# Cross keys loaded in two pieces: 5120 of 6404 keys of four pairs during the own attention, the rest after it

## The chip, the cores and the metric

The kernel runs on the 8 cores of one Trainium2 chip. Every core runs the same program and produces 128 of the 1024 output rows; no core waits for another. The time is that of the slowest core, in device microseconds, and a run's figure is the median of several executions. Engines of a core are named as in the profile: PE (TensorE, matrix products; PEld is its weight load), DVE (VectorE), ACT (ScalarE), POOL (GpSimd) and SP (SyncE, which here only issues DMAs). Each engine runs its own list of instructions in order and waits on counters (semaphores) that other engines and DMAs raise.

## The reference

Two transformer blocks on x (1024 tokens of 128 features), with a context of 6404 rows of 128 features and a conditioning vector. Three attentions with 16 heads of 8 features stand in a row:

```python
h = layer_norm(x) * (1 + scale_msa) + shift_msa            # block L0
q, k, v = split(h @ qkv_w + qkv_b)
x = x + (mha(q, k, v) @ self_o_w + self_o_b) * gate_msa     # "own": 1024 keys
q = layer_norm(x, norm2_g, norm2_b) @ q_w + q_b
k, v = split(context @ kv_w + kv_b)
x = x + mha(q, k, v) @ cross_o_w + cross_o_b                # "cross": 6404 keys
x = x + mlp(x) * gate_mlp
# block L1
q = ada_ln(x, cond) @ Wq + bq
k, v = split(ada_ln(context, cond) @ Wkv + bkv)
x = x + mha(q, k, v) @ Wp + bp                              # "last": 6404 keys
```

mha is softmax(q k^T / sqrt(8)) v for each head.

## The kernel before

**Stages.** The kernel computes the three attentions `own`, `cross` and `last` one after the other. Each core makes the keys and values of all 1024 or 6404 rows itself and attends with its 128 queries. Work on keys is done in chunks of 512 rows: 2 for own, 13 each for cross and last (the thirteenth has 260 rows). The 16 heads are taken as 8 pairs.

**Keys through memory.** A chunk's keys come out of PE (L911) to ACT, are split into three bf16 parts, and are stored to a DRAM tensor (`own_k_parts`, `cross_k_parts`, `last_k_parts`). The first seven cross chunks (0 to 6, `EARLY`) are made before the own attention and split by DVE. The other six (7 to 12) are made beside the own attention and split by POOL (L454 to L458). All cross chunks are stored by POOL's own DMA queue (L466); `stored(c)` is the semaphore that counts a store, one for every fourth chunk (`STORES`).

**The ring.** SP then loads the keys of one pair into one of four ring slots (`keys0` to `keys3`, 128 partitions by 51*128 = 6528 columns), with `load_pair` (L349 to L363): six DMAs to a pair, each 16 partitions by all keys. Slot rows that hold no parts are filled with ones by POOL (L423, L443 to L445), because the maximum of each query is added to the scores through them; the 124 columns beyond 6404 are filled with zeros. Own keys lie in columns 0 to 1023, cross and last keys in columns 0 to 6403. Pair number n over all attentions takes slot n modulo 4, and from the fifth pair on `load_pair` waits until the old pair of that slot has been scored (L351 to L354).

**Order of SP's queue around the change.** The program's order is the order of the DMAs: keys of own pairs 0 to 3; `load_nat` for the first two last chunks; own pairs 4 to 7, each after the own scores of the pair four earlier (L379); then a wait for the fills of POOL (L382) and `wait_keys(CROSS)` (L383), which waits for the last four cross chunks to be stored; then cross pairs 0 to 3 (L384); then two more `load_nat` (L386), which bring rows 1024 to 2047 of the context for the last attention; then a list of stores and loads with due times (L389 to L394).

**What an attention does.** For each pair PE multiplies queries with keys to find the maximum of each query (`event`, L946 to L968; for pair 0 with two chunks at a time), DVE reduces them (L747), cuts the maximum into three parts, PE transposes them and DVE copies them into the queries (L740, L741). Then PE makes the scores (`scores`, L981), ACT takes the exponential (L557) and PE sums the values (L997). The maxima of the next pair run between the scores of this one. In `event`, PE waits for the pair's keys before its first product (L961). Between these, a table (`BESIDE`) puts pieces of the chunks of the last attention: from the first batch of the cross attention on DVE takes row statistics of a chunk's `nat` rows (L654), each waiting for `nat_loaded` (L685).

**POOL's order.** Fills; roots of the own rows; fills for the context (L441 to L445); for each cross chunk the split, if it is one of the last six, and the store; two roots; then a wait for the cross values, ones for the last values, and the root of the cross token (L473).

Of the kernel before, what the change touches and what calls it, by code (L numbers as in the profile page):

```python
# [53 lines left out]
BEHIND = {"own": 3, "cross": 5, "last": 5}  # L54
STORES = 4
EARLY = 7
HEAD = 2
HEAD_AT = 4

# [22 lines left out]
class Attention:  # L82
# [9 lines left out]
    def __init__(self, index, name, keys, extra, ramp):  # L92
        self.index, self.name, self.keys = index, name, keys
        self.tiles = -(-keys // P)
        self.per_pair = -(-self.tiles // TILES)
        self.batches = PAIRS * self.per_pair
        self.chunks = -(-keys // CHUNK)
        self.events = []
        for p in range(PAIRS + 1):
            behind = 0 if p == 1 else BEHIND[name]  # L100
            wide = 2 if p == 0 else 1
            chunks = [("chunk", p, list(range(c, min(c + wide, self.chunks))), half)
                      for c in range(0, self.chunks, wide) for half in range(2)] if p < PAIRS else []
            turn = [("turn", p - 1, None, None)] if p else []
            self.events += chunks[:behind] + turn + chunks[behind:]
        self.turn_at = [self.events.index(("turn", p, None, None)) for p in range(PAIRS)]
        self.extra, self.ramp = extra, ramp

    def batch_tiles(self, g):
        b = g % self.per_pair  # L110
# [30 lines left out]
def block_program(nc, a, out):  # L141
# [52 lines left out]
    with ExitStack() as ctx:  # L194
# [128 lines left out]
        @block.sync  # L323
        def _(sp):
            sp.dma_start(cols[:, :], a["cols"]).then_inc(sem("cols_loaded"), 16)
            sp.dma_start(nat[:, :, :, :], a["x_all"].rearrange("p (c t) n -> p c t n", c=2)).then_inc(sem("x_all_loaded"), 16)
            sp.dma_start(w[:, 0:W_EARLY, :], a["w"][:, 0:W_EARLY, :]).then_inc(sem("w_early_loaded"), 16)
            sp.dma_start(x[:, :], a["x_own"]).then_inc(sem("x_loaded"), 16)
            sp.dma_start(wide[:, :, :], a["rows"].partition_broadcast(P)).then_inc(sem("wide_loaded"), 16)
            sp.dma_start(place32, a["place"]).then_inc(sem("place_loaded"), 16)  # L330
            for k in range(len(CTX_LOADS) - 1):
                r = slice(CHUNK * CTX_LOADS[k], min(CHUNK * CTX_LOADS[k + 1], CTX))
                sp.dma_start(ctx_t[:, r], a["ctx_t"][:, r]).then_inc(sem(f"ctx_t_loaded{k}"), 16)

            def load_nat(c):

                sp.wait_ge(sem("normalised"), normed_before(c) - 1)
                s = sem(f"nat_loaded{c.index % 2}")
                sp.dma_start(nat[:, c.index % 2, 0:c.full, :],
                             a["ctx"][:, c.first // P:c.first // P + c.full, :]).then_inc(s, 16)  # L340
                if c.rows % P:
                    sp.dma_start(nat[0:c.rows % P, c.index % 2, c.full, :], a["ctx_rest"]).then_inc(s, 16)

            def store_keys(c):
                sp.wait_ge(*split_done(c))
                sp.dma_start(k_dram[c.at.name][:, :, c.first:c.first + c.rows].rearrange("j f n -> f j n"),
                             kp[:, c.index % STORES, :, 0:c.rows]).then_inc(stored(c)[0], 16)

            def load_pair(at, p):  # L349
                n = PAIRS * at.index + p  # L350
                if n >= SLOTS:  # L351

                    old = ATT[(n - SLOTS) // PAIRS]
                    sp.wait_ge(sem(f"{old.name}_scored"), ((n - SLOTS) % PAIRS + 1) * old.per_pair)  # L354
                for half in range(2):
                    h = 2 * p + half
                    first = HALF * half + PARTS
                    rows = k_dram[at.name].rearrange("j (d h) n -> (j d) h n", h=HEADS)
                    for s in RUNS:
                        sp.dma_start(ring[n % SLOTS][first:first + 2 * DH, 0:at.keys],  # L360
                                     rows[s * DH:(s + 2) * DH, h, :]
                                     ).then_inc(sem(f"pair_loaded{n % SLOTS}"), 16)
                        first += 2 * DH  # L363

            def wait_keys(at):
                for c in chunks[at.name][-STORES:]:
                    sp.wait_ge(*stored(c))

            sp.dma_start(w[:, W_EARLY:, :], a["w"][:, W_EARLY:, :]).then_inc(sem("w_loaded"), 16)
            for c in chunks["own"]:  # L370
                store_keys(c)

            sp.wait_ge(sem("token_rows"), SLOTS + 1)
            wait_keys(OWN)
            for p in range(SLOTS):
                load_pair(OWN, p)
            for c in chunks["last"][:HEAD]:
                load_nat(c)
            for p in range(SLOTS, PAIRS):  # L379
                load_pair(OWN, p)  # L380

            sp.wait_ge(sem("context_rows"), 2 * SLOTS + 2)  # L382
            wait_keys(CROSS)  # L383
            for p in range(SLOTS):  # L384
                load_pair(CROSS, p)
            for c in chunks["last"][HEAD:2 * HEAD]:  # L386
                load_nat(c)

            todo = [(STEP * k + NORM_AT + TILES, load_nat, (c,)) for k, c in enumerate(chunks["last"][2 * HEAD:])]  # L389
            todo += [(0, store_keys, (c,)) for c in chunks["last"][:HEAD]]  # L390
            todo += [(STEP * k + KEYS_AT + TILES + 1, store_keys, (c,)) for k, c in enumerate(chunks["last"][HEAD:])]
            todo += [(CROSS.per_pair * (p + 1), load_pair, (CROSS, p + SLOTS)) for p in range(PAIRS - SLOTS)]
            for _, load, what in sorted(todo, key=lambda t: t[0]):
                load(*what)  # L394
            wait_keys(LAST)
            for p in range(PAIRS):
                load_pair(LAST, p)
            sp.wait_ge(sem("last_tokens"), 1)
            sp.dma_start(out, y[:, :]).then_inc(sem("out_stored"), 16)
            sp.wait_ge(sem("out_stored"), 16)  # L400
# [3 lines left out]
        def _(pool):  # L404
# [16 lines left out]
            fill(place[:, :, :, :], 0.0, "place_zeroed")  # L421
            fill(queries["own"][:, :, :], 0.0, "token_rows")
            for r in ring:  # L423
                fill(r[:, 0:TOKENS], TWO_ONES, "token_rows")

            rooted = 0

# [13 lines left out]
            for at in (CROSS, LAST):  # L441
                fill(queries[at.name][:, :, :], 0.0, "context_rows")
            for r in ring:  # L443
                fill(r[:, CTX:], 0.0, "context_rows")
                fill(r[:, TOKENS:CTX], TWO_ONES, "context_rows")  # L445
            step = 0

            def split(c):
# [19 lines left out]
            for c in chunks["last"][:HEAD]:  # L468
                root(c.index % 2, len(c.tiles))

            pool.wait_ge(sem("valued"), chunks["cross"][-1].index + 1)
            ones_and_zeros(pool, LAST, 5)
            root(TOKEN_SLOT, 1)  # L473
# [11 lines left out]
        def _(act):  # L485
# [50 lines left out]
            def queries_in(at):  # L536


                act.wait_ge(*((sem("token_rows"), SLOTS + 1) if at is OWN else (sem("context_rows"), 2 * SLOTS + 2)))
                for n, pairs in enumerate(PLACED):  # L540
                    act.wait_ge(sem(f"{at.name}_q_rows"), n + 1)
                    bank, k = place_of(pairs[0])
# [343 lines left out]
        def _(pe):  # L886
# [59 lines left out]
            def event(at, e):  # L946
# [12 lines left out]
                n = PAIRS * at.index + p  # L959
                if chunks[0] == 0 and half == 0:  # L960
                    pe.wait_ge(sem(f"pair_loaded{n % SLOTS}"), 16 * 6 * (n // SLOTS + 1))  # L961

                    pe.wait_ge(sem(f"{at.name}_q_placed"), 1 + PLACED.index(next(g for g in PLACED if p in g)))
                for k, c in enumerate(chunks):
                    c0, width = c * CHUNK, at.chunk_width(c)
                    last = nc.tensor.matmul(ps[:, bank + k, 0:width], queries[at.name][:, p, half * P:(half + 1) * P],  # L966
                                            ring[n % SLOTS][:, c0:c0 + width], start=True, stop=True)
                last.then_inc(sem(f"{at.name}_max_scored"), 1)  # L968

            def scores(at, g):  # L970
                p = g // at.per_pair
                if g % at.per_pair == 0:

                    pe.wait_ge(sem(f"{at.name}_max_free"), at.turn_at[p] + 1)
                if g >= 2:

                    pe.wait_ge(sem(f"{at.name}_exps"), g - 1)
                keys = ring[(PAIRS * at.index + p) % SLOTS]
                for n, t in enumerate(at.batch_tiles(g)):
                    for half in range(2):  # L980
                        last = nc.tensor.matmul(ps[:, S_BANK + 2 * (g % 2) + half, n * P:(n + 1) * P],  # L981
                                                keys[:, t * P:(t + 1) * P],
                                                queries[at.name][:, p, half * P:(half + 1) * P],
                                                start=True, stop=True)
                last.then_inc(sem(f"{at.name}_scored"), 1)
# [174 lines left out]
```

## Time and profile before

| | |
|---|---|
| median of 3 executions | 541.99 us (541.94 to 568.93) |
| profiled execution | 538.64 us |
| its slowest core, the one profiled | core 5, span 536.8 us |
| spans of the 8 cores | 523.9 to 536.8 us |
| PE busy | 453.6 us (84%) |
| DVE busy | 398.5 us (74%) |
| ACT busy | 310.0 us (58%) |
| POOL busy | 99.8 us (19%) |
| DMA | 42.56 MB, mean 79 GB/s |
| hardware queue (SP's), share of 16 engines | 37.1% |
| software queue (POOL's) | 3.6% |

The profiled execution's own time is 538.64 us, 1.8 us more than the span of its slowest core; the median of the other executions lies 3.35 us above it. Busy shares are means over the whole span. All times in the rows are microseconds from the start of that span on core 5.

### The profile page before, as it was taken

To read this page: it belongs to the slowest core of one execution; us is meant where nothing else is said; L and a number is where in the kernel's file an instruction comes from. 1 tells how busy PE (TensorE), PEld (TensorE's weight loads), DVE (VectorE), ACT (ScalarE), POOL (GpSimd) and SP (SyncE) were. 2 spreads that over 40 slices of the span, in tenths; PEclk is the share of its full clock that TensorE was granted. 3 is DMA by queue.
4 is the path that set the end of the run, shared out by engine and by line. 5 is a ranking of instruction groups with operands and counts; after the bars stand their busy time and mean duration, and the time that the engine had idled before them with its cause. 6 is when DMAs were issued, how large, how long until landed. Compare 5 with 4: busy or idle time off the path is not lost.

```text
span 536.8 us, 11123 instructions; the slowest of 8 cores (523.9 to 536.8 us)
## 1 busy us (share of the span) xinstructions
PE 453.6 (84%) x4526; PEld 233.4 (43%) x4526; DVE 398.5 (74%) x904; ACT 310.0 (58%) x390; POOL 99.8 (19%) x122
## 2 busy tenths in 40 slices
PE   1296599838499999999999997476999999999996
PEld 1264245414244545554545553323444544444443
DVE  5946879549689898899899821287988898898800
ACT  1276166614346766767767687122566666666674
POOL 6802155602200222222222120000000000000000
PEclk9997599959999999999999999577999999999998
DMA  7828533199906144707111007990062362300000
GB/s 177 318 73 160 131 68 110 48 141 137 187 2 109 55 93 100 125 19 141 51 51 40 31 32 106 138 137 4 1 93 47 47 94 47 49 1 1 2 1 6
DMA packets 15674, 42.56 MB, mean 79 GB/s; under 512 B 3284, under 2 KB 9432, under 8 KB 13960
## 3 DMA queue, kind: packets, MB, share of 16 engines
q1 hardware_dynamic: 14216, 36.94, 37.1%
q0 software_dynamic: 1408, 4.92, 3.6%
q8 instruction: 36, 0.59, 0.5%
q14 instruction: 14, 0.11, 0.1%
HBM read 31.16 MB, written 10.69 MB: 78 GB/s over the span
## 4 chain that ended last, share of the span: by engine, by line
PE 62%; DVE 20%; DMA 9%; issue 4%; ACT 3%; SPq 2%; POOL 0%; POOLq 0%; ACTq 0%
PE ps L997 20%; PE ps L966 17%; PE ps L981 15%; DVE max_part L747 10%; DMA nat<-in_ctx 5%; PE ps L911 4%; DVE xh L676 3%; DMA cross_k_parts<-kp 2%; PE ps L921 2%; SPq L360 2%; DMA x<-in_x_own 2%; PE ps L893 1%; DVE max_parts L766 1%; PE ps L1008 1%; PE ps L942 1%
## 5 line engine op out<-in xcount | busy, mean ns | idle before, releaser
L747 DVE TENSOR_REDUCE max_part<-ps 128x1 f32<-128x512 f32 (+2 forms) x422 | 286.0, 700 | 41.6 <-PE ps L966 37.6
L557 ACT ACTIVATE probs<-ps 128x1024 f32<-128x1024 f32 (+1 forms) x224 | 226.0, 1010 | 134.6 <-PE ps L981 133.5
L966 PE MATMUL ps<-keys,cross_queries 128*128 128x512 bf16 (+1 forms) x208 | 77.7, 388 | 11.8 <-DVE max_part L747 7.5
L966 PE MATMUL ps<-keys,last_queries 128*128 128x512 bf16 (+1 forms) x208 | 78.4, 390 | 7.5 <-DVE max_part L747 5.1
L997 PE MATMUL ps<-probs,cross_values 128*17 128x256 f32 x816 | 65.8, 388 | 0.4 <-ACT probs L557 0.2
L997 PE MATMUL ps<-probs,last_values 128*17 128x256 f32 x816 | 65.3, 386 | 0.7 <-ACT sums L562 0.4
L981 PE MATMUL ps<-last_queries,keys 128*128 128x128 bf16 x816 | 63.6, 221 | 0.5 <-DVE last_queries L741 0.5
L981 PE MATMUL ps<-cross_queries,keys 128*128 128x128 bf16 x816 | 63.2, 220 | 0.2 <-DVE cross_queries L741 0.2
L981 PEld LDWEIGHTS ps<-last_queries,keys 128*128 128x128 bf16 x816 | 53.2, 99 | 17.6 <-issue 8.1
L981 PEld LDWEIGHTS ps<-cross_queries,keys 128*128 128x128 bf16 x816 | 52.8, 98 | 17.2 <-issue 7.0
L966 PEld LDWEIGHTS ps<-keys,cross_queries 128*128 128x128 bf16 x208 | 19.9, 98 | 57.6 <-DVE max_part L747 36.7
L966 PEld LDWEIGHTS ps<-keys,last_queries 128*128 128x128 bf16 x208 | 19.7, 98 | 52.4 <-DVE max_part L747 43.8
L433 POOL TENSOR_TENSOR rstd<-mv,minus_half 128x4 f32<-128x4 f32 (+2 forms) x19 | 17.4, 918 | 127.2 <-DVE mv L667 127.1
L781 DVE TENSOR_REDUCE num<-ps 128x16 f32<-128x64 f32 x24 | 4.2, 215 | 46.2 <-PE ps L1008 46.1
L676 DVE TENSOR_SCALAR xh<-nat,mv,rstd 128x128 f32<-128x128 f32 (+1 forms) x59 | 36.9, 852 | 0.1
L454 POOL TENSOR_TENSOR kr<-kf,kp 128x512 f32<-128x512 f32 (+1 forms) x19 | 21.0, 1105 | 84.0 <-ACT kp L508 84.0
L500 ACT ACTIVATE kf<-ps,cols 128x512 f32<-128x512 f32 (+1 forms) x28 | 18.9, 674 | 16.1 <-PE ps L911 15.5
L997 PEld LDWEIGHTS ps<-probs,cross_values 128*17 128x17 f32 x816 | 14.0, 95 | 29.8 <-issue 18.8
L997 PEld LDWEIGHTS ps<-probs,last_values 128*17 128x17 f32 x816 | 13.8, 95 | 25.3 <-issue 21.7
L508 ACT ACTIVATE kp<-ps,cols 128x512 bf16<-128x512 f32 (+1 forms) x28 | 18.8, 671 | 5.6 <-DMA cross_k_parts<-kp 5.6
L458 POOL TENSOR_TENSOR kp<-kr,kp 128x512 bf16<-128x512 f32 (+1 forms) x19 | 21.1, 1110 | 1.5
L654 DVE BATCH_NORM_STATS2 stats<-nat 128x6 f32<-128x128 f32 (+1 forms) x59 | 16.2, 284 | 6.7 <-DMA nat<-in_ctx 4.3
(127 smaller groups left out, 409.4 us busy)
## 6 DMA issues: line engine op xcount, KB each, us to landing
keys<-cross_k_parts SPq DMA_DIRECT2D x48, 200.1 KB, 8.7
keys<-last_k_parts SPq DMA_DIRECT2D x48, 200.1 KB, 8.5
cross_k_parts<-kp POOLq DMA_DIRECT2D x12, 384.0 KB, 5.9
last_k_parts<-kp SPq DMA_DIRECT2D x12, 384.0 KB, 4.4
nat<-in_ctx SPq DMA_DIRECT2D x12, 256.0 KB, 3.8
w<-in_w SPq DMA_DIRECT2D x2, 960.0 KB, 14.7
keys<-own_k_parts SPq DMA_DIRECT2D x48, 32.0 KB, 3.0
last_values<-in_ctx_t SPq DMA_DIRECT2D x1, 1024.0 KB, 17.1
```

Of the source, the lines that this page charges most:

```text
L433: nc.gpsimd.tensor_tensor(rstd[:, slot, 0:tiles], mv[:, slot, 0:tiles, 1], minus_half[:, 0:tiles], ALU.pow).then_inc(sem("roots"), 1)
L454: nc.gpsimd.tensor_tensor(kr[:, i, r], kf[:, i, r], parts(0), ALU.subtract).then_inc(sem("pool_split"), 1)
L458: nc.gpsimd.tensor_tensor(parts(2), kr[:, i, r], parts(1), ALU.subtract).then_inc(split_done(c)[0], 1)
L500: nc.scalar.activation(kf[:, c.index % 2, 0:c.rows], ps[:, banks(c)[1], 0:c.rows], ACT.Identity, bias=KEYS[c.at.name][1])
L508: nc.scalar.activation(kp[:, c.index % STORES, SLOT_OF[0], 0:c.rows], ps[:, banks(c)[1], 0:c.rows], ACT.Identity, bias=KEYS[c.at.name][1]) ...
L557: nc.scalar.activation(probs[:, g % 2, :, 0:n, :].rearrange("p s t q -> p s (t q)"), src, ACT.Exp, scale=SCALE).then_inc(sem(f"{at.name}_e ...
L676: return nc.vector.tensor_scalar(target, source, mv[0:r, slot, t, 0:1], rstd[0:r, slot, t:t + 1], ALU.subtract, ALU.mult)
L747: nc.vector.tensor_reduce(max_part[:, p % 2, half, k:k + 1], src.rearrange("p b n -> p (b n)"), AX_X, ALU.max).then_inc(sem(f"{at.name}_ma ...
L911: nc.tensor.matmul(ps[:, banks(c)[1], 0:c.rows], KEYS[c.at.name][0], source(c)[:, 0:c.rows], start=True, stop=True).then_inc(sem("keyed"), 1)
L966: last = nc.tensor.matmul(ps[:, bank + k, 0:width], queries[at.name][:, p, half * P:(half + 1) * P], ring[n % SLOTS][:, c0:c0 + width], st ...
L981: last = nc.tensor.matmul(ps[:, S_BANK + 2 * (g % 2) + half, n * P:(n + 1) * P], keys[:, t * P:(t + 1) * P], queries[at.name][:, p, half * ...
L997: last = nc.tensor.matmul(ps[32 * n:32 * n + VW, O_BANK, 0:2 * P], values[at.name][:, t, p, :], probs[:, g % 2, :, n, :], start=(t < TILES ...
```

## The change

Three things, which belong together:

1. Own keys lie at the end of each ring slot: `ring_at` is 6528 - 1024 = 5504 for the own attention and 0 for the others. POOL fills columns 5504 to 6527 with ones before the own attention, and columns 0 to 5503 before the cross attention. The 124 columns beyond 6404 are now filled with zeros once all own scores are done (`pads_zeroed`), after POOL has issued the last cross store.
2. SP loads the first 5120 keys (`CUT`, ten chunks) of cross pairs 0 to 3 as soon as cross chunks 6 to 9 are stored, without a wait for the slot, since columns 0 to 5119 hold no own keys. These 24 DMAs raise semaphores of their own (`cut_loaded`).
3. After `wait_keys(CROSS)` SP loads the other 1284 keys of these four pairs, 24 further DMAs, each pair after the own scores of its slot. PE waits for both pieces of a pair, and before the first cross product for the zeros.

Cross pairs 4 to 7 and all last pairs are loaded whole, as before.

```diff
+CUT = 10 * CHUNK
...
+        self.ring_at = CTX_TILES * P - keys if keys == TOKENS else 0
...
-            def load_pair(at, p):
+            def load_pair(at, p, first_key=0, end_key=None):
                 n = PAIRS * at.index + p
-                if n >= SLOTS:
+                cols = slice(first_key, end_key or at.keys)
+                into = slice(at.ring_at + cols.start, at.ring_at + cols.stop)
+                loaded = f"cut_loaded{p}" if end_key else f"pair_loaded{n % SLOTS}"
+                if n >= SLOTS and (at is not CROSS or p >= SLOTS or first_key):
...
-                        sp.dma_start(ring[n % SLOTS][first:first + 2 * DH, 0:at.keys],
-                                     rows[s * DH:(s + 2) * DH, h, :]
-                                     ).then_inc(sem(f"pair_loaded{n % SLOTS}"), 16)
+                        sp.dma_start(ring[n % SLOTS][first:first + 2 * DH, into],
+                                     rows[s * DH:(s + 2) * DH, h, cols]
+                                     ).then_inc(sem(loaded), 16)
...
-            sp.wait_ge(sem("context_rows"), 2 * SLOTS + 2)
+            sp.wait_ge(sem("context_rows"), SLOTS + 2)
+            for c in chunks["cross"][CUT // CHUNK - STORES:CUT // CHUNK]:
+                sp.wait_ge(*stored(c))
+            for p in range(SLOTS):
+                load_pair(CROSS, p, 0, CUT)
             wait_keys(CROSS)
             for p in range(SLOTS):
-                load_pair(CROSS, p)
+                load_pair(CROSS, p, CUT)
             for c in chunks["last"][HEAD:2 * HEAD]:
                 load_nat(c)
...
             for r in ring:
-                fill(r[:, 0:TOKENS], TWO_ONES, "token_rows")
+                fill(r[:, OWN.ring_at:], TWO_ONES, "token_rows")
...
             for r in ring:
-                fill(r[:, CTX:], 0.0, "context_rows")
-                fill(r[:, TOKENS:CTX], TWO_ONES, "context_rows")
+                fill(r[:, 0:OWN.ring_at], TWO_ONES, "context_rows")
...
+            pool.wait_ge(sem("own_scored"), OWN.batches)
+            for r in ring:
+                fill(r[:, CTX:], 0.0, "pads_zeroed")
             pool.wait_ge(sem("valued"), chunks["cross"][-1].index + 1)
...
                     pe.wait_ge(sem(f"pair_loaded{n % SLOTS}"), 16 * 6 * (n // SLOTS + 1))
+                    if at is CROSS and p < SLOTS:
+                        pe.wait_ge(sem(f"cut_loaded{p}"), 16 * 6)
...
+                    if at is CROSS and p == 0:
+                        pe.wait_ge(sem("pads_zeroed"), SLOTS)
```

Every read of the ring by PE adds `at.ring_at` to its column.

## Rows read from the trace of the kernel before

**Rows 1.** The page, the chain that ended last, its shares by line.
```profile
PE ps L997 20%; PE ps L966 17%; PE ps L981 15%; DVE max_part L747 10%; DMA nat<-in_ctx 5%; PE ps L911 4%; DVE xh L676 3%; DMA cross_k_parts<-kp 2%; PE ps L921 2%; SPq L360 2%; DMA x<-in_x_own 2%; PE ps L893 1%; DVE max_parts L766 1%; PE ps L1008 1%; PE ps L942 1%
```

**Rows 2.** SP's queue in order of time: start us, duration us, line, transfer, count.
```profile
66.59 19.54 SPq L360 DMA_DIRECT2D keys<-own_k_parts  x24
106.94 11.13 SPq L360 DMA_DIRECT2D keys<-cross_k_parts  x24
118.11 1.26 SPq L339 DMA_DIRECT2D nat<-in_ctx  x2
```

**Rows 3.** The same order of time for PE and ACT; in brackets the idle before.
```profile
115.03 0.50 PE L942 MATMUL ps<-qp,place 128*128 128x128 bf16 x3 [1.44 <-DVE qp L730]
115.63 0.56 ACT L545 ACTIVATE cross_queries<-ps 64x128 bf16<-64x128 f32 x2 [1.63 <-PE ps L942]
118.93 1.86 PE L966 MATMUL ps<-keys,cross_queries 128*128 128x512 bf16 x4 [3.39 <-DMA keys<-cross_k_parts]
```

**Rows 4.** DVE in order of time, 138 to 151 us.
```profile
139.28 1.95 DVE L747 TENSOR_REDUCE max_part<-ps 128x1 f32<-128x512 f32 x3 [0.21 <-PE ps L966]
145.50 0.29 DVE L654 BATCH_NORM_STATS2 stats<-nat 128x6 f32<-128x128 f32 x1 [4.28 <-DMA nat<-in_ctx]
...
148.36 0.69 DVE L747 TENSOR_REDUCE max_part<-ps 128x1 f32<-128x512 f32 x1 [0.58 <-PE ps L966]
149.64 1.29 DVE L747 TENSOR_REDUCE max_part<-ps 128x1 f32<-128x512 f32 x2 [0.59 <-PE ps L966]
```

**Rows 5.** Stretches: PE, PEld, DVE, ACT, POOL busy (count), clock, DMA share, GB/s.
```profile
115.00:119.00 4.00, 0.58 (x4) 0.34 (x5) 2.32 (x9) 0.55 (x2) 0.00 (x0) 0.50 1.05 143
...
136.00:141.00 5.00, 3.56 (x36) 1.94 (x36) 4.24 (x10) 2.54 (x3) 2.37 (x3) 1.00 1.05 154
...
146.00:150.00 4.00, 3.56 (x24) 1.40 (x28) 2.83 (x6) 0.79 (x1) 0.00 (x0) 0.61 0.41 123
```

**Rows 6.** DMAs, 107 to 142 us: queue packets, MB, share; issues, median us to landing.
```profile
q1 hardware_dynamic: 744, 4.87, 99.6%
...
keys<-cross_k_parts SPq DMA_DIRECT2D x24, 200.1 KB, 16.0
...
nat<-in_ctx SPq DMA_DIRECT2D x2, 256.0 KB, 27.2
```

**Rows 7.** POOL in order of time: cross stores of chunks 9, 11, 12; the token's root.
```profile
84.15 0.78 POOL L466 DMA_DIRECT2D cross_k_parts<-kp  x1 [0.30 <-POOL kp L458]
...
99.94 0.78 POOL L466 DMA_DIRECT2D cross_k_parts<-kp  x1 [0.30 <-POOL kp L458]
...
103.63 0.78 POOL L466 DMA_DIRECT2D cross_k_parts<-kp  x1 [0.29 <-POOL kp L458]
...
110.79 0.55 POOL L433 TENSOR_TENSOR rstd<-mv,minus_half 128x1 f32<-128x1 f32 x1 [3.27 <-DVE mv L667]
```

**Rows 8.** DMAs, 82 to 92 us, columns as in Rows 6.
```profile
q0 software_dynamic: 112, 0.39, 10.0%
...
cross_k_parts<-kp POOLq DMA_DIRECT2D x2, 384.0 KB, 4.3
keys<-own_k_parts SPq DMA_DIRECT2D x6, 32.0 KB, 2.6
```

**Rows 9.** DMAs, 38 to 60 us, columns as in Rows 6.
```profile
q0 software_dynamic: 716, 2.54, 54.9%
...
cross_k_parts<-kp POOLq DMA_DIRECT2D x7, 384.0 KB, 9.2
```

**Rows 10.** POOL's groups by shape: count, busy us, mean ns, idle before.
```profile
L417 POOL MEMSET keys<- 128x2690 f32 x4 | 9.3, 2331 | 0.0
...
L417 POOL MEMSET keys<- 128x62 f32 x4 | 0.6, 140 | 0.0
```

**Rows 11.** PE in order of time: the last scores of the own attention.
```profile
102.88 0.62 PE L981 MATMUL ps<-own_queries,keys 128*128 128x128 bf16 x8
```

More of the change, by code:

```diff
@@ L107, in __init__ @@
         self.extra, self.ramp = extra, ramp
+        self.ring_at = CTX_TILES * P - keys if keys == TOKENS else 0
+        self.cut = CUT if name == "cross" else 0
     def batch_tiles(self, g):
@@ L536, in queries_in @@
             def queries_in(at):
-                act.wait_ge(*((sem("token_rows"), SLOTS + 1) if at is OWN else (sem("context_rows"), 2 * SLOTS + 2)))
+                act.wait_ge(*((sem("token_rows"), SLOTS + 1) if at is OWN else (sem("context_rows"), SLOTS + 2)))
                 for n, pairs in enumerate(PLACED):
@@ L966, in event @@
                     last = nc.tensor.matmul(ps[:, bank + k, 0:width], queries[at.name][:, p, half * P:(half + 1) * P],
-                                            ring[n % SLOTS][:, c0:c0 + width], start=True, stop=True)
+                                            ring[n % SLOTS][:, at.ring_at + c0:at.ring_at + c0 + width],
+                                            start=True, stop=True)
                 last.then_inc(sem(f"{at.name}_max_scored"), 1)
@@ L981, in scores @@
                         last = nc.tensor.matmul(ps[:, S_BANK + 2 * (g % 2) + half, n * P:(n + 1) * P],
-                                                keys[:, t * P:(t + 1) * P],
+                                                keys[:, at.ring_at + t * P:at.ring_at + (t + 1) * P],
                                                 queries[at.name][:, p, half * P:(half + 1) * P],
```

## The prediction

> **What bounds the kernel now.** I read the page's chain first: TensorE and VectorE lines hold nearly all of it, and the one large piece that is neither is a DMA, 5% of the span in nat<-in_ctx [rows 1]. The question is where that piece lies and what stands in front of it. SP's queue in order of time answers it: SP issues the last loads of the own attention until 86.13 us (66.59 + 19.54), does nothing for 20 us because it waits for the last cross chunk to be stored, issues 24 loads of cross keys from 106.94 in 11.13 us, and only then, at 118.11, the two nat loads [rows 2]. Two stalls follow.
>
> The first is at the start of the cross attention. TensorE places the first queries at 115.03, ScalarE has copied them out at 116.19, and the first cross matmul begins at 118.93, after 3.39 us of waiting for keys [rows 3]. Call that start S; no work other than the keys holds it, so it can't be earlier than 116.2.
>
> The second is 22 us later. VectorE ends its reductions at 141.23 and then waits 4.28 us for nat, till 145.50 [rows 4]. TensorE and ScalarE run dry with it, and TensorE comes back slow: granted clock 1.00 (2.4 GHz) in 136 to 141 us, 0.61 in 146 to 150, so partly at 1.2 GHz [rows 5]. VectorE waits 0.58 and 0.59 us for that slower TensorE right afterwards, against a gap of 0.21 before the stall [rows 4].
>
> The nat loads took 27.2 us to land, two loads of 256 KB [rows 6]. They lie in SP's queue behind all 24 key loads. Those move 4.87 MB in 35 us at a 99.6% share of the engines: **140 GB/s** [rows 6]. This rate and the order of that queue decide the case.
>
> **The change part by part.**
>
> Start of the cut loads. They wait for cross chunks 6 to 9. Chunk 9's store is issued at 84.15 [rows 7] and such a store lands 4.3 us later when the engines are otherwise quiet [rows 8], so at 88.45. SP has been free since 86.13 [rows 2]. First issue: 88.6 instead of 106.94, 18.3 us earlier. The own keys sit in columns 5504 to 6527, so the cut loads need no wait for the own scores.
>
> What must land before S now. Before, pair 0 alone: 6 x 204,928 B = 1.23 MB, 8.8 us at 140 GB/s, of the 11.99 us from issue to S; the other 3.2 us is issue, latency and completion. After, pair 0's last 1284 keys go out behind the cut loads of all four pairs in the same queue. Cut: 24 x 16 rows x 10,240 B = 3.93 MB, 28.1 us at 140. Pair 0's rest: 6 x 41,088 B = 0.25 MB, 1.8 us. The 140 GB/s stood for 35 us with the engines full [rows 6], so I take it for the cut rows of 10,240 B too. By the Trainium skill ("DMA: Bandwidth & Descriptors", Anatomy of one DMA) a DMA costs about 2.0 us plus its bytes at 436 GB/s; as an estimate from that page all 5.17 MB with the stores would need 13.9 us, S would be 116.2 and the sum that of rival A. By that rule 4.87 MB would have taken 13.2 us where the trace shows 35, so the trace does not agree with it for these loads.
>
> Stores in between. Chunks 10, 11 and 12 (0.99 MB) are now stored while the cut loads run. The engine time of a store shows twice: 0.39 MB took 10.0% of 10 us in quiet, 2.5 us for 0.99 MB [rows 8]; 2.54 MB took 54.9% of 22 us beside other loads, 4.7 us for 0.99 MB [rows 9]. If the key loads are slowed by something the stores do not use, the price is nothing. I take 3.4 us, the middle of the two rows, and keep 0 and 4.7.
>
> S after = 88.6 + 3.2 + 28.1 + 3.4 + 1.8 = **125.1**, 6.2 us later than now. Ends: without the stores' time 121.7; with 4.7 and 1 us more for small rows 127.4.
>
> Does chunk 12's store hold up the rest instead? It is issued at 103.63 [rows 7]; beside loads a store lands after 9.2 us [rows 9], so about 112.8. The 24 rest loads then take 11.1 us to issue [rows 2], pair 0's six till 115.6, and wait in the queue behind the cut loads, whose data ends about 122. It decides only if it lands later than some 119. No compute waits for these three stores before the cross attention.
>
> The nat loads. SP issues them after the rest loads, at about 124; behind pair 0's rest another 0.74 MB is queued, 5.3 us, then nat. They land at about 132. VectorE needs them at 141.23 + 6.2 = 147.4, so with 15 us to spare. **The 4.28 us wait goes**, and with it the slow restart: 0.58 + 0.59 less an ordinary gap of 0.21, 0.9 us. I count 5.2 us. Behind it no DMA is late: VectorE and TensorE follow each other as in the rest of the cross stage. The first store_keys and load_nat behind move with the compute.
>
> GpSimd. Before the own attention four fills of 2690 and four of 62 elements become four of 2752: 2331 x 2752/2690 = 2385 ns each, 9.5 us for 9.9 [rows 10], ahead of an idle stretch; nothing. The pad fills (4 x 140 ns) now stand behind chunk 12's store and a wait for the last own scores, which end at 103.5 [rows 11]; GpSimd comes there at about 106.4. The next that waits behind them is the token's root, asked for at 110.79 [rows 7], with over 2 us between. TensorE's new wait for the pads is over by 107.1. Nothing. Five more TensorE waits (pads, four cut_loaded) and 24 more SP issues have that cover; if it were gone, the issues would cost up to 11.1 us.
>
> Sum against the profiled execution, 538.64 us with a span of 536.8: +6.2 - 4.3 - 0.9 = **+1.0**, so 539.6. The runs' median stands 3.35 us above that execution, 541.99; with the same step **543.0**.
>
> **The rivals.**
>
> A. The loads are much quicker when started early. If cut loads, stores and pair 0's rest (5.17 MB) all land by 116.2, S moves 2.7 us forward: -2.7 - 5.2 = -7.9, **534.1**. It needs 5.17 MB in some 24.4 us, 212 GB/s. Against it stands 140 GB/s over the whole backlog; for it, that mean is of this one stretch, when all cores load at once. A half-way case is a start between 116.2 and 121.7.
>
> B. The stores starve, and the kernel is slower. If chunk 12's store gets through only when the cut loads end, at about 122 plus 1 us, the rest loads go out then: six issues till 126, 2.6 us to land as for the own keys [rows 8], S = 128.7. +9.8 - 5.2 = +4.6, **546.6**. It decides once that store lands after 119. For it: stores took 9.2 us beside loads and 4.3 in quiet [rows 8, 9], and chunk 11's store, issued at 99.94, is ahead in the same queue [rows 7]. Against: key rows were 2 KB in the busy row, and even twice 9.2 us from 99.94 is 118.3. The Trainium skill, on the same page (Queues, rings and completion order), says that an engine takes turns between its queues a whole packet at a time; by that rule the long key rows would slow a store more than the short ones of the trace did, and that speaks for B. No run here shows a store beside long key rows.
>
> C. The change doesn't bring its loads forward: SP reaches them only when the own attention is over. Then the cut of four pairs stands before the start from 106.9: S = 106.9 + 3.2 + 28.1 + 1.8 = 140, +21.1 - 5.2, **558**. Against: SP is idle from 86.13, and the first part skips the wait for the own scores. It is slower by 2% from a first issue at 98 on.
>
> D. The nat wait goes but its 5.2 us are lost to another wait before 150 us. +6.2, **548**. No other late transfer shows there.
>
> **How the numbers follow.** Forecast (S from 121.7 to 127.4; -2.4 to +3.3, 539.6 to 545.3): 0.72. A, whole or in part: 0.13. B: 0.09. C: 0.02. D: 0.03. Unnamed: 0.01. The predicted time is 543.0. The range takes the forecast, most of partial A and B: 537.5 to 547. Two per cent, 10.8 us, is about what a measurement of this kernel tells from no change. No case is faster by that: 0.02 for what I don't see. Slower by that is C and the unseen: 0.04. Within: 0.94.
>
> **What the profile after would show.** SP's first cut issue at about 88.6; if at 106, C. The DMA share near full from 90 to about 128 at some 140 GB/s, more where stores run; if the engines go quiet before 116, A. TensorE's first cross matmul at 122 to 127 after 6 to 11 us of waiting for keys. Chunk 12's store landing by 119 and the rest issued from there; later, B. VectorE's nat wait gone and no slow stretch about 150 us. The prediction is wrong if S stays at or before 119, or if S is late and the kernel is still clearly faster.

## The result, and the profile after

The changed kernel's median is 535.26 us, 0.9885 of the kernel before (95% interval 0.9847 to 0.9924): 4 to 8 us less, about 6.2 on 541.97. In some executions the cores of one die show a lower granted clock and the kernel takes some per cent longer: one of the four here (566.32 us) did, and ratios and means over executions leave such executions out. A second measurement gave 0.9878 (0.9837 to 0.9919). The forecast was 543.0 with a range of 537.5 to 547.0 and no change as the likeliest; the time lies below the range. In that second measurement every core gained on average: over ten executions of before and six of after, the mean span of a core fell from 532.0 to 526.6 us and that of the slowest from 536.9 to 530.2.

SP's queue in order of time, changed kernel (start, duration, line, transfer, count; the slowest core is now core 4; answers to [rows 2]):

```profile
67.27 19.15 SPq L366 DMA_DIRECT2D keys<-own_k_parts  x24
89.75 37.50 SPq L366 DMA_DIRECT2D keys<-cross_k_parts  x48
127.29 0.90 SPq L342 DMA_DIRECT2D nat<-in_ctx  x2
```

The cut loads start 17 us earlier than the key loads of [rows 2], and the 48 issues hold one long gap. SP's own waits between 80 and 135 us show it (line, what it waited for, us, times, longest): the first line is the wait for the last cross store, the second that for chunk 9's store, ahead of the cut loads.

```profile
SPq L373 <- DMA cross_k_parts<-kp: 14.0, 1, 14.0
...
SPq L390 <- DMA cross_k_parts<-kp: 3.2, 1, 3.2
```

TensorE and VectorE in order of time, the idle before in brackets; answers to [rows 3] and [rows 4]:

```profile
115.51 0.50 PE L954 MATMUL ps<-qp,place 128*128 128x128 bf16 x3 [1.43 <-DVE qp L742]
121.05 1.49 PE L982 MATMUL ps<-keys,cross_queries 128*128 128x512 bf16 x3 [5.04 <-DMA keys<-cross_k_parts]
...
144.84 0.28 DVE L666 BATCH_NORM_STATS2 stats<-nat 128x6 f32<-128x128 f32 x1
```

The wait for keys grew from 3.39 to 5.04 us; the wait for nat, 4.28 us before, has no bracket any more. The DMAs from 92 to 117 us, after the same manner as [rows 6]:

```profile
q1 hardware_dynamic: 720, 3.61, 71.1%
q0 software_dynamic: 288, 0.99, 19.6%
...
keys<-cross_k_parts SPq DMA_DIRECT2D x19, 160.0 KB, 10.6
cross_k_parts<-kp POOLq DMA_DIRECT2D x2, 384.0 KB, 12.1
cross_k_parts<-kp POOLq DMA_DIRECT2D x1, 195.0 KB, 12.3
```

In 25 us SP's queue moved 3.61 MB, 144 GB/s, **and** GpSimd's stores moved 0.99 MB in the same time. The page's chain tells the rest in one line: `nat<-in_ctx`, 5% of the span in [rows 1], is no longer among its first fifteen, and the stores (`cross_k_parts<-kp`) have grown from 2% to 4%.

```profile
PE ps L1014 19%; PE ps L982 16%; PE ps L998 15%; DVE max_part L759 14%; DMA cross_k_parts<-kp 4%; DVE xh L688 3%; PE ps L923 3%; PE ps L933 2%; ACT probs L569 2%; DMA x<-in_x_own 2%; PE ps L905 1%; PE ps L954 1%; DVE max_parts L778 1%; PE ps L1025 1%; ACT kp L520 1%
```

One core doesn't show what all eight do, so I read five points on each core's timeline: Q, the first placement of cross queries (115.03 in [rows 3]); S, the first cross matmul; N, the first row statistics of a nat row (145.50 in [rows 4]); M, the transposition ahead of the MLP; and, as the end, the start of the last TensorE row (two matmuls). Means over the eight cores of one execution, us:

| kernel | Q to S | S to N | N to M | M to end | sum |
|---|---|---|---|---|---|
| before | 3.60 | 26.41 | 191.25 | 196.43 | 417.7 |
| after | 5.37 | 22.34 | 190.28 | 196.09 | 414.1 |
| after, again | 5.02 | 22.30 | 190.29 | 196.09 | 413.7 |
| x1, nat early | 3.52 | 22.12 | 190.27 | 196.10 | 412.0 |
| x2, two pairs cut | 1.50 | 22.99 | 190.08 | 196.06 | 410.6 |
| x3, ring only | 3.38 | 26.85 | 191.63 | 196.25 | 418.1 |
| x4, pieces late | 23.31 | 22.08 | 190.28 | 196.08 | 431.8 |
| x5, stores in the backlog | 3.63 | 26.12 | 191.28 | 196.10 | 417.1 |
| x7, one pair cut, nat early | 1.50 | 22.96 | 190.07 | 196.07 | 410.6 |
| x8, rest without the store | 4.45 | 23.25 | 190.20 | 196.03 | 413.9 |

Those last two matmuls take 0.8 us on seven cores of before and 0.5 us on every core of the changed kernel; with their ends the sums are 418.4, 414.6 and, again, 414.2.

The stretch ahead of Q is no part of the change: from the first own matmul to Q it takes 58.4 to 58.6 us in every kernel. When that first own matmul comes differs by 10 us and more between cores of one execution (46 to 57 us in the profiles of before and after alike), which adds noise to each time.

### The profile page after: what moved, and what is told of

Its sections match the earlier page's. It is cut to its first block, busy times and chain, and to the rows that moved or that the text cites. A ratio compares the mean times of both kernels' runs of the same rounds, so it can differ in the third digit from the quotient of the medians.

```text
span 533.8 us, 11086 instructions; the slowest of 8 cores (518.5 to 533.8 us)
## 1 busy us (share of the span) xinstructions
PE 440.7 (83%) x4460; PEld 233.1 (44%) x4526; DVE 397.4 (74%) x904; ACT 309.6 (58%) x390; POOL 100.0 (19%) x122
## 4 chain that ended last, share of the span: by engine, by line
PE 59%; DVE 24%; DMA 6%; issue 5%; ACT 5%; SPq 1%; POOL 0%; POOLq 0%; ACTq 0%
PE ps L1014 19%; PE ps L982 16%; PE ps L998 15%; DVE max_part L759 14%; DMA cross_k_parts<-kp 4%; DVE xh L688 3%; PE ps L923 3%; PE ps L933 2%; ACT probs L569 2%; DMA x<-in_x_own 2%; PE ps L905 1%; PE ps L954 1%; DVE max_parts L778 1%; PE ps L1025 1%; ACT kp L520 1%
## 5 line engine op out<-in xcount | busy, mean ns | idle before, releaser
L982 PE MATMUL ps<-keys,last_queries 128*128 128x512 bf16 (+1 forms) x180 | 67.3, 388 | 8.2 <-DVE max_part L759 5.4
L982 PE MATMUL ps<-keys,cross_queries 128*128 128x512 bf16 (+1 forms) x175 | 65.3, 388 | 9.1 <-DMA keys<-cross_k_parts 5.0
L982 PE MATMUL ps<-keys,own_queries 128*128 128x512 bf16 x27 | 12.4, 473 | 10.5 <-issue 9.3
```

## The experiments

After the result stood two questions: what the nat wait alone is worth, and why S is late by 1.8 us (mean) where 6.2 was forecast.

**x1: the nat loads alone.** The kernel before, with the two nat loads moved up in SP's queue.

```diff
-            for p in range(SLOTS):
+            for p in range(2):
                 load_pair(CROSS, p)
             for c in chunks["last"][HEAD:2 * HEAD]:
                 load_nat(c)
+            for p in range(2, SLOTS):
+                load_pair(CROSS, p)
```

> The kernel before with one move in SP's queue: the two nat loads go out after the keys of cross pairs 0 and 1 instead of after pair 3. It prices the nat wait by itself. Theory (the wait is the queue's order, worth 4.3 us and 0.9 us of slow restart): nat lands by about 130 us, VectorE's wait is gone, the start S of the cross matmuls stays where it was, time 5.2 us less, 0.990 of before. Rival (the wait is replaced by another before 150 us): S and the wait for nat as said, time within 1 us of before.

Measured: 0.9838 (0.9806 to 0.9870) of before, 531.1 us. SP's queue and VectorE on the slowest core:

```profile
106.04 5.64 SPq L360 DMA_DIRECT2D keys<-cross_k_parts  x12
115.28 1.38 SPq L339 DMA_DIRECT2D nat<-in_ctx  x2
116.70 5.98 SPq L360 DMA_DIRECT2D keys<-cross_k_parts  x12
...
140.06 0.28 DVE L656 BATCH_NORM_STATS2 stats<-nat 128x6 f32<-128x128 f32 x1
```

The nat wait is gone, S stands where it was (3.52 against 3.60), and the stages behind Q are 5.7 us shorter, against 5.2 expected. The rival falls. The kernel as a whole gains more, 8.7 us: the mean core 6.0, the slowest 7.8. Before, the wait for nat differed between the cores, from 1.4 to 6.1 us in one profile, and the kernel's time is that of the core on which all adds up worst. With one move in a queue the stages behind Q are 1.7 to 2.1 us shorter than in the changed kernel; the two ratios differ the same way (0.9838 against 0.9885 and 0.9878), but their intervals overlap.

**x2: two pairs cut instead of four.** The changed kernel; pairs 2 and 3 are loaded whole after the last store.

```diff
+CUT_PAIRS = 2
...
-            for p in range(SLOTS):
+            for p in range(CUT_PAIRS):
                 load_pair(CROSS, p, 0, CUT)
             wait_keys(CROSS)
             for p in range(SLOTS):
-                load_pair(CROSS, p, CUT)
+                load_pair(CROSS, p, CUT if p < CUT_PAIRS else 0)
```

> The changed kernel with only pairs 0 and 1 cut; pairs 2 and 3 are loaded whole after the last cross chunk is stored. Theory (in the changed kernel S is set by the store of chunk 12, which lands 12.3 us after its issue because four pairs of cut loads fill the engines): with half the cut loads the store lands within 7 us, at about 110, S is 1.2 to 2 us after the first query placement (L942 of before) instead of 3.2 to 7.5, nat still lands before VectorE wants it, time 7.9 us below before (0.985) and 2 to 4 us below the changed kernel. Rival (S is set by the rate of the loads, the store is by chance): S stays 4 to 6 us after the placement, time as the changed kernel's.

Measured: 0.9824 (0.9782 to 0.9866), 530.2 us. TensorE at the start of the cross attention now waits for the copied queries and not for keys:

```profile
113.99 1.49 PE L983 MATMUL ps<-keys,cross_queries 128*128 128x512 bf16 x3 [1.28 <-ACT cross_queries L558]
```

S is 1.4 to 1.8 us after Q on all eight cores. So cutting pairs 2 and 3 as well costs S some 3.7 us. Whether by the store or by the queue, this run doesn't tell; x8 does.

**x3: the ring alone.** The changed kernel without any cut: own keys at the end of the slots, pads zeroed late, pairs loaded whole after the last store.

```diff
-            for c in chunks["cross"][CUT // CHUNK - STORES:CUT // CHUNK]:
-                sp.wait_ge(*stored(c))
-            for p in range(SLOTS):
-                load_pair(CROSS, p, 0, CUT)
             wait_keys(CROSS)
             for p in range(SLOTS):
-                load_pair(CROSS, p, CUT)
+                load_pair(CROSS, p)
```

> Only the first part of the change: own keys at the end of the ring slots, pads zeroed after the own scores, all four cross pairs loaded whole after the last store as before. Theory (the place of the own keys costs and brings nothing): time within 1 us of before, nat wait of 2 to 6 us there. Rival (the moved fills or columns let the own attention start earlier, since three cores of the changed kernel reach the cross attention at 104 to 110 us and only one of before did): most cores reach it below 111 us, time 3 us less.

Measured: 0.9991 (0.9963 to 1.0019). The nat wait stands as before (5.51 us on the slowest core). Many cores started early in its profile, yet the time is that of before: early cores are chance and not an effect of the fills.

```profile
145.11 0.29 DVE L662 BATCH_NORM_STATS2 stats<-nat 128x6 f32<-128x128 f32 x1 [5.51 <-DMA nat<-in_ctx]
```

**x4: the two pieces, but late.** The changed kernel with the cut loads behind the wait for the last store: the same 48 loads, with no store beside them.

```diff
-            for c in chunks["cross"][CUT // CHUNK - STORES:CUT // CHUNK]:
-                sp.wait_ge(*stored(c))
+            wait_keys(CROSS)
             for p in range(SLOTS):
                 load_pair(CROSS, p, 0, CUT)
-            wait_keys(CROSS)
```

> The changed kernel with the cut loads moved behind the wait for the last cross store, so the same two pieces of 10,240 and 2568 B a row go out with no store beside them. It tells why key rows moved at some 200 GB/s in the changed kernel and 140 before. Theory 'in step' (16 engines that carry neighbouring rows in step hold each other up, and a store in between breaks the step): a cut row takes 1.1 us throughout, 140 GB/s, S about 33 us after SP's first issue, time about 16 us above before. Theory 'row length' (10,240 B rows move faster than 12,808 B rows as such): a cut row takes 0.8 us, 200 GB/s, S about 24 us after the first issue, time about 7 us above before.

Measured: 551.95 us against 538.76. The DMAs on the slowest core, 106 to 133 us:

```profile
q1 hardware_dynamic: 720, 3.77, 102.4%
...
keys<-cross_k_parts SPq DMA_DIRECT2D x23, 160.0 KB, 12.4
```

3.77 MB in 27 us is 140 GB/s: 10,240 B a row is no faster than 12,808, so 'row length' falls. (By their packet records the cut rows of the changed kernel moved at 138 to 166 GB/s on the eight cores, and not at some 200, from which the expectation starts.) From SP's first issue to S pass 29.0 to 33.4 us on the eight cores, mean 31.5, near the 33 of 'in step', which x5 tests further. In the changed kernel the same loads, with 0.99 MB of stores among them, take 28.4 to 33.0, mean 30.7. The cut rows by themselves, from the first packet to the last, take 25.8 to 28.8 us without stores, mean 27.6, and 23.7 to 28.5 us with them, mean 26.1 (26.3 in the changed kernel run again). **The stores cost the loads nothing**; why the loads are even a little quicker beside them stays open. That x4 is the slowest kernel here is the late start of its loads: S comes 23.3 us after Q.

**x5: stores put into the backlog of before.** Three stores of 384 KB, of a constant tile, from GpSimd.

```diff
             root(TOKEN_SLOT, 1)
+            pool.wait_ge(sem("place_ready"), 1)
+            for i in range(3):
+                pool.dma_start(spare[i].rearrange("j f n -> f j n"),
+                               place[:, 0:4, :, :].rearrange("p s j r -> p (s j r)").rearrange("p (j n) -> p j n", j=PARTS)
+                               ).then_inc(sem("spare_stored"), 16)
```

> The kernel before with three more stores of 384 KB from GpSimd, of a constant tile to a tensor of its own, issued after the token's root at about 111 us, while the 24 loads of cross keys run. Theory 'in step' (stores in between set the engines that carry neighbouring rows out of step, and the loads become faster): key rows of 12,808 B take about 1.48 us before the stores and 1.0 us or less after them; though 1.2 MB more is moved, the nat loads land as early as before or up to 6 us earlier. Rival (stores only add their own time): rows stay at 1.48 us or more, nat lands 3 to 5 us later and the kernel is 3 to 5 us slower.

Measured: 538.4 us against 539.0; Q to S 3.63 and S to N 26.12, as before. The DMAs from 107 to 145 us:

```profile
q1 hardware_dynamic: 956, 5.12, 81.9%
q0 software_dynamic: 336, 1.18, 19.1%
...
spare<-place POOLq DMA_DIRECT2D x3, 384.0 KB, 23.8
```

The packet records of core 0 give the time of a key row, medians of 48 rows in order of time, the stores beside the fourth to sixth:

```
1444 1549 1536 813 831 822 1413 1427 ns
```

Neither theory holds whole. A row does become as short as 0.8 us beside stores, and nat lands as early as before, both as 'in step' said; but the loads don't become faster, which was its reason: the 384 rows as a whole take as long as ever (37.6 us; 38.0 on core 0 of before). And the rival's 3 to 5 us for 1.18 MB of stores do not appear. What fits: something else than the engines' time sets the pace of these loads, and a row is long because it waits for that. While an engine carries a store, the others' rows would then wait less; that last step is a reading, no run shows it by itself.

**m1: the loads by themselves.** Four stretches of twelve loads of 16 rows: to 16 neighbouring partitions, to every eighth partition, 10,240 B a row to neighbours, and neighbours beside three stores.

```diff
+            for i in range(12):
+                near(i, N, "near")
...
+            for i in range(12):
+                sp.dma_start(ring[2 + i // 8][i % 8:P:8, 0:N], rows[:, i % 8, 0:N]).then_inc(sems["wide"], 16)
...
+            for i in range(12):
+                near(i, 2560, "short")
...
+            for i in range(12):
+                near(i, N, "mixed")
```

> None of the reference is computed: four stretches of twelve loads of 16 rows, one after the other, on all cores. First rows of 12,808 B to 16 neighbouring partitions, as the key loads; then rows of 12,808 B to every eighth partition; then 10,240 B to neighbouring partitions; then as the first with three 384 KB stores from GpSimd beside it. Theory (engines that write neighbouring partitions at the same time share something and slow each other): 1.5, 0.5, 1.2 us a row, and in the fourth stretch 1.0 us or less once the stores have run; 140, 350 or more, 140 GB/s for the first three. Rival (row length or memory reads set the rate): the second stretch is as slow as the first. Rival (a single core's queue): all four are at the same GB/s.

Measured, by stretches inside each of the four (stretch, length, GpSimd busy, clock, DMA share, GB/s):

```profile
3.00:21.00 18.00, 0.00 (x0) 1.00 0.98 130
23.50:35.50 12.00, 0.00 (x0) 1.00 0.93 205
38.00:52.00 14.00, 0.00 (x0) 1.00 0.93 125
54.00:73.00 19.00, 1.56 (x3) 1.00 0.94 182
```

Spread over the partitions the same loads move at 205 GB/s instead of 130; the row's length does next to nothing (packet records over the eight cores: 141 GB/s against 136); and in the last stretch the stores ride on top, 182 GB/s in all, of which 12 x 204,928 B in the 18.4 us that core 0's packet records show are 134 GB/s of keys. So which partitions these loads write sets their pace. Expected were 350 GB/s for the spread loads, which did not come. By the Trainium skill ("SBUF — State Buffer", Door 1: The DMA port swizzle) a transfer's bandwidth depends on how many of 16 ports its partitions reach, and four neighbouring partitions, counted from partition 0, share one. By that rule sixteen neighbours from partition 3, 19, 35, 67, 83 or 99 on, as here and in the kernel's key loads, reach five ports, and every eighth partition reaches eight, 1.6 times as many. The trace agrees: 205 GB/s is 1.6 times 130 (packet records over the eight cores: 209 against 136, 1.5 times). Two patterns are not a proof that ports are the cause, and no run here tried a third.

**x8: what S waits for.** The changed kernel, but the rest loads bring the first 1284 keys again and leave out the last 1284, so they need not wait for chunk 12's store.

```diff
-            wait_keys(CROSS)
             for p in range(SLOTS):
                 load_pair(CROSS, p, CUT)
+            wait_keys(CROSS)
...
-                                     rows[s * DH:(s + 2) * DH, h, cols]
+                                     rows[s * DH:(s + 2) * DH, h, slice(0, CTX - CUT) if first_key else cols]
```

> The changed kernel, but the rest loads bring the first 1284 keys once more instead of the last, so they need no store that is late and go out right behind the cut loads; the wait for the last cross store follows after them. Theory 'store' (S is set by the landing of chunk 12's store, 12.3 us after its issue): TensorE's wait for keys falls from 5 us to about 1 to 2, S 1.4 to 3 us after the first query placement. Theory 'queue' (S is set by the end of the cut loads, behind which the rest lies): S stays 4 to 6 us after the placement.

Measured: Q to S 4.45 us as a mean, against 5.37 and 5.02. SP now issues all 48 loads without a gap, and TensorE on the slowest core still waits 4.88 us:

```profile
87.03 25.70 SPq L366 DMA_DIRECT2D keys<-cross_k_parts  x48
...
117.92 1.86 PE L982 MATMUL ps<-keys,cross_queries 128*128 128x512 bf16 x4 [4.88 <-DMA keys<-cross_k_parts]
```

So it is mainly the queue: pair 0's rest lies behind 3.93 MB of cut loads, and the end of these sets S. The late store adds at most 0.9 us as a mean over cores, from two executions of the changed kernel and one of x8. By packet records S comes 2.2 to 3.0 us after the last cut row here, and 2.7 to 5.4 us after it in the changed kernel, so on single cores the store does count. One core of the eight fell to 1.4 us, one to 2.9; the others stayed at 4.1 to 5.9.

**x6 and x7: the changed kernel again, and a better one.** x7 cuts pair 0 alone, loads pair 1 whole, then nat, then pairs 2 and 3.

```diff
+CUT_PAIRS = 1
...
+            for p in range(2):
+                load_pair(CROSS, p, CUT if p < CUT_PAIRS else 0)
             for c in chunks["last"][HEAD:2 * HEAD]:
                 load_nat(c)
+            for p in range(2, SLOTS):
+                load_pair(CROSS, p)
```

> The changed kernel once more, beside the others. Theory (its gain is 1.8 us lost at S and 5.4 us won behind it, read over all cores, and some more because the slowest core of before had the longest nat wait): 4 to 7 us below before, 0.988, and 3 us above the one with only the nat loads moved.

> Only pair 0 is cut and loaded early, pair 1 whole after the last store, then nat, then pairs 2 and 3. Theory (S needs pair 0 alone, and nat only has to be ahead of pairs 2 and 3): S 1.4 to 1.8 us after the first query placement, no nat wait, time 7 to 10 us below before (0.983), as with two pairs cut and below the changed kernel by 2 to 4 us. Rival (four early pairs are needed, a later pair comes late now): a wait of TensorE for keys of pair 1, 2 or 3 appears and the gain is under 5 us.

Measured: x6 0.9878 (0.9837 to 0.9919), 531.9 us; x7 0.9816 (0.9780 to 0.9853), 529.1 us. S waits for the queries alone, nat for nothing, and no later key wait appeared:

```profile
114.66 1.87 PE L985 MATMUL ps<-keys,cross_queries 128*128 128x512 bf16 x4 [0.91 <-ACT cross_queries L560]
```

x7 beats both kernels: its six executions took 527.2 to 529.8 us, those of x6 529.8 to 534.9. x2 is the same within the intervals, and x1, a change of one line's place, is near.

## Why the prediction was wrong

**The start of the cut loads** was right: 88.6 forecast, 26.4 us ahead of Q; it came 25.8 ahead of Q on core 4 and 25.4 as a mean.

**The price of what must land before S failed.** It was put at 28.1 us for the cut plus 3.4 for the stores, 31.5. On core 4 the packet records show 26.2 us from the first cut row to the last, stores included; 23.7 to 28.5 on the eight cores. Of the bounds 0 and 4.7 us for the stores, 0 was the true one: x4 and x5 show it. The 3.4 was meant as the middle of 2.5 and 4.7, which is 3.6; both rows told how long engines were held by stores, when engines' time was not what the key loads were short of. A DMA share of 99.6% [rows 6] was read as engines that work; in x5 SP's loads held the engines for 81.9% and took as long, and in m1 a wider spread of the same rows over partitions moved them faster. So a good part of that share must have been waiting. The rest of the error is the rate, 138 to 166 GB/s for the cut rows on the eight cores, 151 from the mean of 26.1 us, where 140 was taken from one core. Without stores beside them, in x4, the cut rows took 27.6 us, near the 28.1: the term that was wrong by itself is the stores'.

With that, S on core 4 is 5.54 us after Q: the forecast's 10.1, less 5.3 for cut and stores, plus 0.7 for the first issue. As a mean over cores S moved by +1.8 us and not by +6.2.

**The FIFO of SP's queue** was the right mechanism: x8 shows that the cut loads' end sets S. **Chunk 12's store** was forecast to land at 112.8 and landed at 116.2, 12.3 us after its issue where 9.2 was taken; that it does not decide held to within 0.9 us as a mean, so rival B's mechanism was nearly there, without its price.

**The nat wait** went as forecast: S to N is 4.07 us shorter (forecast 4.28), the stages behind it 1.31 (forecast 0.9). x1 shows the term alone, 5.7 us of stages for 5.2.

**GpSimd** costs nothing, as said. The pad fills run in 0.40 us at 106.69, and the token's root still waits for VectorE and for nothing else:

```profile
106.69 0.40 POOL L427 MEMSET keys<- 128x62 f32 x4
...
111.27 0.55 POOL L443 TENSOR_TENSOR rstd<-mv,minus_half 128x1 f32<-128x1 f32 x1 [3.13 <-DVE mv L679]
```

**The step from one core to the kernel** failed too: the sum of core 5 was put on the kernel as it stood. The measured terms, +1.8 and -5.4, give -3.6 as a mean over cores; the kernel fell by 6.2 and 6.6. On the slowest core of each profile Q to end was 418.7, 420.0 and 420.5 us where the nat wait stands (before, x3, x5) and 415.5 and 415.6 in the two profiles of the changed kernel: 3.1 to 5.0 us less, more than the mean, because the longest nat waits went with the others. Counted to the end of the last two matmuls the mean falls by 3.9 and 4.3 us. The intervals of the two ratios begin at 4.1 and 4.4 us. Of the 7.2 us between the forecast's +1.0 and the kernel's -6.2, 4.4 lie at S, 0.2 behind it, and 2.6 between the cores' mean and the kernel. What may be left beyond that stays open; the spread of the cores' first own matmul is larger, and no run here took it apart.

Of the rivals, A named the time (534.1) but not the way: the loads did not reach 212 GB/s, S did not move forward. C and D did not occur. Of the two signs of being wrong that the prediction gave, the second came: S was late, at 121.05, and the kernel still clearly faster.

## What to carry to other kernels

Order a DMA queue by when each transfer is needed: two small loads moved ahead of the keys of pairs 2 and 3, needed later, were worth 5.7 us of stages and 8.7 us of kernel, without any earlier start. An early start for one or two pairs added 1.4 us of stages to that; an early start for all four, with the two small loads last, took some 2 us back. Before pricing a transfer beside another by engine time, ask what the slow one waits for: the loads to 16 neighbouring partitions kept the engines' share at 98 to 100% and left room for stores. And work a stall out on every core, since the time is the worst core's.

## What the runs showed of the hardware

Loads of 16 rows to 16 neighbouring partitions moved at 125 to 153 GB/s with no store beside them (before, x4, m1), at 10,240 B a row about as fast as at 12,808 (m1); to every eighth partition at 205. Stores from all partitions beside them were free (1.18 MB in x5, 0.99 MB in the changed kernel), though each took 9 to 16 us to land in the changed kernel and 16 to 28 us in x5, where 4.3 was the quiet figure [rows 8].

A short gap can be followed by a slow stretch too. On core 4 of the changed kernel TensorE, after a gap of 1.1 us at 139 us, ran at a mean granted clock of 0.58 (1.2 GHz for most of the stretch), and S to N took 23.8 us there against 21.9 to 22.3 on others (columns as in Rows 5):

```profile
140.00:144.00 4.00, 3.87 (x30) 2.33 (x30) 2.19 (x5) 1.72 (x2) 1.00 (x1) 0.58 0.34 98
144.00:150.00 6.00, 5.18 (x56) 2.36 (x49) 6.00 (x13) 2.79 (x4) 0.00 (x0) 1.00 0.00 0
```

Every core of every kernel here has this gap of 1.1 us, and on most the clock stays at 1.00; cores 1 and 3 of before show the slow stretch as well. So the gap alone doesn't decide, and what does stays open. In x2 and x7 four of the eight cores show it, with the same 2 us, and in x1 none, which is why S 2 us earlier than in x1 brought them less than that.
